# Attention output product and the first router's logits cut in four pieces over the steps; attention tokens of groups 5 to 7 transposed by DMA

## The diff under test

The output product of a group is issued in four pieces of one tile each (two pieces in group 1), at steps named by `out_steps`, and its reader waits for all four. The 16 matmuls of the first router's logits, four at a time at steps 49, 54, 61 and 62 before, are issued at steps 48, 49, 50 and 55. The tokens of groups 5, 6 and 7 are no longer transposed by TensorE: GpSimd writes them as four blocks of 128 columns into `xs4`, with one more copy, and SyncE's queue transposes them by DMA into `XT`, which has four buffers now. GpSimd splits a group's tokens one turn earlier. On VectorE `add_attention` and `centre2` come later in the group, and `squares2` one group later.

```diff
-GATE_STEPS = (8 * (NG - 2) + 1, 8 * (NG - 2) + 6, 8 * (NG - 1) + 5, 8 * (NG - 1) + 6)
+GATE_STEPS = tuple(8 * (NG - 2) + t for t in (0, 1, 2, 7))
+TURNED = 5
-        XT = sb("XT", [128, 3, TG], F16)
+        XT = sb("XT", [128, 4, 4, 128], F16)
+        xs4 = sb("xs4", [128, 2, 4, 128], F16)
...
+            def x_turn(g):
+                sp.wait_ge(xs_pool, g)
+                sp.wait_ge(s_mm, 8 * (g - 3))
+                sp.dma_start_transpose(XT[:, g % 4], xs4[:, g % 2].rearrange("p t c -> p (t c)")).then_inc(xt_in[g % 2], 16)
...
             for g in range(3, NG):
+                if TURNED <= g + 1 < NG:
+                    x_turn(g + 1)
                 send(g, 0)
                 read_back(g - 1, 1)
                 send(g, 1)
                 read_back(g, 0)
                 if 4 <= g < NG - 1:
                     x2_turn(g - 4)
+            x2_turn(3)
             read_back(NG - 1, 1)
-            for g in range(3, NG - 1):
+            for g in range(4, NG - 1):
                 x2_turn(g)
...
-            def attn_out(g):
+            def attn_out(g, tiles):
                 pe.wait_ge(z_cp, 4 * g + 4)
-                for t in range(4):
+                for t in tiles:
...
-                last.then_inc(ao_mm, 1)
+                last.then_inc(ao_mm, len(tiles))
...
+            def out_steps(g):
+                return {1: (6, 7), NG - 2: (3, 4, 5, 6), NG - 1: (2, 3, 5, 6)}.get(g, (3, 5, 6, 7))
...
-                if t == (2 if g == 1 else 1) and 1 <= g < NG - 2:
+                if t == (2 if g == 1 else 1) and 1 <= g < TURNED - 2:
                     x_transpose(g + 2)
...
-                if t == (6 if g == 1 else 3) and g >= 1:
-                    if g + 2 < NG:
+                if g >= 1 and t in out_steps(g):
+                    first_tile = out_steps(g).index(t) * 4 // len(out_steps(g))
+                    if first_tile == 0 and g + 2 < TURNED:
                         pe.wait_ge(xt_cp, g + 3)
-                    else:
+                    elif first_tile == 0:
                         pe.wait_ge(h2_done, g - 1)
-                    attn_out(g - 1)
+                    attn_out(g - 1, range(first_tile, first_tile + 4 // len(out_steps(g))))
...
             for g in range(2, NG):
                 z_take(g - 1, 3)
-                if g + 2 < NG:
+                if g + 2 < TURNED:
                     x_take(g + 2)
-                if g == 2:
-                    squares2(0)
                 if g + 2 < NG:
                     y_take(g + 2, 0)
+                squares2(g - 2)
                 z_take(g, 0)
                 if g + 2 < NG:
                     y_take(g + 2, 1)
-                add_attention(g - 1)
-                centre2(g - 1)
                 z_take(g, 1)
                 if g == NG - 1:
                     gate_logits(0)
+                    add_attention(g - 1)
+                    centre2(g - 1)
                 z_take(g, 2)
-                squares2(g - 1)
+                if g < NG - 1:
+                    add_attention(g - 1)
+                    centre2(g - 1)
             z_take(NG - 1, 3)
+            squares2(NG - 2)
             gate_softmax(0)
...
+            def split_columns(g, full):
+                done = 2 * TURNED - 2 + 3 * (g - TURNED)
+                pairs = xs4[0:P, g % 2, :, 0:2 * R].rearrange("p t (f r) -> p t f r", r=2)
...
+                v.tensor_copy(pairs[:, :, :, 0], full).then_inc(xn_pool, 1)
...
+                v.tensor_tensor(pairs[:, :, :, 1], full, pairs[:, :, :, 0], ALU.subtract).then_inc(xn_pool, 1)
...
+                v.tensor_copy(xs4[0:P, g % 2, :, 2 * R:4 * R], xs4[0:P, g % 2, :, 0:2 * R]).then_inc(xs_pool, 1)
...
             for g in range(1, NG):
-                if 5 <= g + 3 < NG:
-                    split_rows(g + 3)
+                if 5 <= g + 4 < NG:
+                    split_rows(g + 4)
                 norm2(g - 1)
```

More of the change, by code:

```diff
@@ L214, in build @@
         x2t_in = [sem("x2t_in0"), sem("x2t_in1")]
+        xt_in = [sem("xt_in0"), sem("xt_in1")]
+        xs4_pad = sem("xs4_pad")
         w1_split, gate_mm, gate_dve, gate_act, b3_hi = (
@@ L252, in x2_ready, with x_ready @@
                 eng.wait_ge(x2t_in[g % 2], 16 * len([n for n in range(g % 2, g + 1, 2) if n not in BY_PE]))
+        def x_ready(eng, g):
+            if g < TURNED:
+                eng.wait_ge(xt_cp, g + 1)
+            else:
+                eng.wait_ge(xt_in[g % 2], 16 * ((g - TURNED) // 2 + 1))
         def x2_cols(g):
@@ L431, in y_project @@
             def y_project(g, k):
-                pe.wait_ge(xt_cp, g + 1)
+                x_ready(pe, g)
                 if g == 1 and k == 0:
@@ L442, in y_project @@
                 for i in range(4):
-                    last = mm(ps[R * i:R * i + R, y_bank(g, k), 0:TG], scoreP[:, k, 8 * i:8 * i + 8, :].rearrange("p f m -> p (f m)"), XT[:, g % 3, :],
+                    last = mm(ps[R * i:R * i + R, y_bank(g, k), 0:TG].rearrange("p (t n) -> p t n", t=4),
+                              scoreP[:, k, 8 * i:8 * i + 8, :].rearrange("p f m -> p (f m)"), XT[:, g % 4, :, 0:P],
                               start=True, stop=True)
@@ L457, in y_part @@
                 slot = 4 * (p % 2) + 2 * (p // 2)
-                mm(ps[:, bank, cols], scoreW[:, slot:slot + 2].rearrange("p h f r -> p (h f r)"), XT[:, 0, cols],
+                tiles = slice(0, 4) if b is None else slice(2 * b, 2 * b + 2)
+                mm(ps[:, bank, cols].rearrange("p (t n) -> p t n", n=P),
+                   scoreW[:, slot:slot + 2].rearrange("p h f r -> p (h f r)"), XT[:, 0, tiles, 0:P],
                    start=True, stop=True).then_inc(yd_mm, 1)
@@ L468, in scores @@
                 if g == 0:
-                    key = (2 * bb + cj) * P
                     for i in range(2):
@@ L475, in scores @@
                                 last = mm(ps[0:P, 2 * (n % 2) + j, i * TB:(i + 1) * TB],
-                                          XT[F * j:F * j + F, 0, key:key + P],
+                                          XT[F * j:F * j + F, 0, 2 * bb + cj, 0:P],
                                           YS[F * j:F * j + F, 0, 2 * pair + hl, bb * TB:(bb + 1) * TB],
@@ L484, in scores @@
                         last = mm(ps[k0:k1, 2 * (n % 2) + j, 0:TG].rearrange("p (h n) -> p h n", h=2),
-                                  XT[:, g % 3, (2 * bb + cj) * P + k0:(2 * bb + cj) * P + k1],
+                                  XT[:, g % 4, 2 * bb + cj, k0:k1],
                                   YS[:, g % 3, 4 * half + 2 * j:4 * half + 2 * j + 2, bb * TB:(bb + 1) * TB],
@@ L723, in _ @@
             pe.wait_ge(h2_done, NG - 1)
-            attn_out(NG - 1)
+            attn_out(NG - 1, range(4))
             for e in range(3, E + 1):
@@ L898, in x_take @@
                 dve.wait_ge(xt_mm, g + 1)
-                if g >= 3:
-                    dve.wait_ge(s_mm, 8 * (g - 2))
-                v.tensor_copy(XT[:, g % 3, :].rearrange("p (t n) -> p t n", t=4),
+                if g >= 4:
+                    dve.wait_ge(s_mm, 8 * (g - 3))
+                v.tensor_copy(XT[:, g % 4, :, 0:P],
                               half_bank(7 if g else 1, 128, 4)[:, :, 0:P]).then_inc(xt_cp, 1)
@@ L928, in z_take @@
                 if g >= 2:
-                    dve.wait_ge(ao_mm, g - 1)
+                    dve.wait_ge(ao_mm, 4 * g - 4)
                 v.tensor_copy(ZS[:, g % 2, half, bb * TB:(bb + 1) * TB],
@@ L934, in add_attention @@
                 rows = slice(4 * g, 4 * g + 4)
-                dve.wait_ge(ao_mm, g + 1)
+                dve.wait_ge(ao_mm, 4 * g + 4)
                 dve.wait_ge(mirrored, 2)
@@ L1365, in _ @@
             v.memset(x2s[:], 0.0).then_inc(x2s_pad, 1)
+            v.memset(xs4[:], 0.0).then_inc(xs4_pad, 1)
             pool.wait_ge(half_set, 1)
@@ L1380, in split_rows @@
                 high, low, full = parts(rows)
+                if g >= TURNED:
+                    split_columns(g, full)
+                    return
                 pool.wait_ge(xn_pool, 2 * g - 1)
@@ L1384, in split_rows @@
                 v.tensor_tensor(low, full, high, ALU.subtract).then_inc(xs_pool, 1)
+            def split_columns(g, full):
+                done = 2 * TURNED - 2 + 3 * (g - TURNED)
+                pairs = xs4[0:P, g % 2, :, 0:2 * R].rearrange("p t (f r) -> p t f r", r=2)
+                if g == TURNED:
+                    pool.wait_ge(xs4_pad, 1)
+                if g >= TURNED + 2:
+                    x_ready(pool, g - 2)
+                pool.wait_ge(xn_pool, done + 1)
+                v.tensor_copy(pairs[:, :, :, 0], full).then_inc(xn_pool, 1)
+                pool.wait_ge(xn_pool, done + 2)
+                v.tensor_tensor(pairs[:, :, :, 1], full, pairs[:, :, :, 0], ALU.subtract).then_inc(xn_pool, 1)
+                pool.wait_ge(xn_pool, done + 3)
+                v.tensor_copy(xs4[0:P, g % 2, :, 2 * R:4 * R], xs4[0:P, g % 2, :, 0:2 * R]).then_inc(xs_pool, 1)
             def norm2(g):
```

## The program it belongs to

```python
h = tokenizer(x)                       # (16, 250-odd windows, 64), symmetric in the 64 bins
h = h + attn(layernorm(h))             # 8 heads, keys and queries inside one signal
h = h + ffn(layernorm(h))              # 4 experts, top 2, and a shared MLP

def attn(q_input):                     # b=16, s=windows, f=64, h=8
    q, k, v = (q_input.reshape(b * s, f) @ W for W in (Wq, Wk, Wv))   # each (b, s, f, h)
    qkt = einsum('bifh,bjfh->bijh', q, k)
    attn = sigmoid(qkt * SCALE)
    wv = einsum('bijh,bjfh->bifh', attn, v)
    return relu(wv.reshape(b * s, f * h) @ Wo)

gates = softmax(x @ gW + gb)           # the router; top 2 of 4, then softmax of those two
```

## Where the time went without the edit

| | before |
|---|---|
| median of 3 runs | 160.98 us |
| the profiled execution's own time | 159.91 us |
| its span | 158.1 us |
| TensorE busy | 147.6 us (93%) |
| ScalarE busy | 117.5 us (74%) |
| VectorE busy | 111.9 us (71%) |
| GpSimd busy | 55.5 us (35%) |
| mean granted TensorE clock, share of full speed | 0.978 |

### Its profile

One profiled execution on the slowest core, in us unless ns is written; L12 is line 12 of the kernel. 1 busy time (PEld: TensorE's weight loads), 2 busy tenths in 40 slices (PEclk: granted clock), 3 DMA queues, 4 the chain that ended last, 5 costly groups with the idle time before them and its releaser, 6 DMA issues.

```text
span 158.1 us, 6710 instructions
## 1 busy us (share of the span) xinstructions
PE 147.6 (93%) x2856; PEld 86.6 (55%) x2856; DVE 111.9 (71%) x281; ACT 117.5 (74%) x163; POOL 55.5 (35%) x102
## 2 busy tenths in 40 slices
PE   7998786999998999999999999999999999999971
PEld 2477422454565667564745545453566477476571
DVE  2597998998777667658683435789568987878661
ACT  3698883977977897969789797679738867848520
POOL 7000019696798774562617162436100000000000
PEclk9999758999999999999999999999999999999999
DMA  4480000265796684946585705010000010000112
GB/s 121 103 255 0 4 0 0 67 196 117 225 261 186 198 230 133 295 75 214 148 262 160 173 4 37 0 37 0 6 4 21 15 36 24 15 26 12 37 32 69
DMA packets 16722, 15.02 MB, mean 95 GB/s; under 512 B 4780, under 2 KB 15952, under 8 KB 16628
## 3 DMA queue, kind: packets, MB, share of 16 engines
q1 hardware_dynamic: 15924, 13.99, 33.1%
q10 hardware_dynamic: 768, 0.59, 1.2%
HBM read 9.06 MB, written 4.60 MB: 86 GB/s over the span
## 4 chain that ended last, share of the span: by engine, by line
PE 78%; ACT 7%; DVE 7%; POOL 4%; issue 2%; POOLq 0%; DVEq 0%
PE ps L502 17%; PE ps L484 16%; PE ps L610 9%; PE ps L626 9%; PE ps L513 5%; PE ps L668 4%; PE ps L636 3%; PE ps L690 2%; PE ps L711 2%; PE ps L354 2%; ACT area L1236 2%; PE ps L443 2%; PE ps L539 1%; PE ps L475 1%; ACT square L1234 1%
## 5 line engine op out<-in xcount | busy, mean ns | idle before, releaser
L1301 ACT ACTIVATE probs<-ps 125x1000 f32<-125x1000 f32 x64 | 61.4, 1008 | 11.0 <-PE ps L484 7.8
L502 PE MATMUL ps<-probs,xn 124*32 124x250 f32 (+1 forms) x512 | 39.9, 375 | 0.4 <-ACT probs L1301 0.3
L484 PE MATMUL ps<-YS,XT 128*32 128x500 f16 x448 | 35.6, 376 | 0.5 <-issue 0.4
L1319 ACT ACTIVATE area<-ps,wf 128x500 f32<-128x500 f32 x32 | 21.1, 672 | 7.6 <-PE ps L610 7.6
L502 PEld LDWEIGHTS ps<-probs,xn 124*32 124x32 f32 (+1 forms) x512 | 16.5, 109 | 12.4 <-issue 2.0
L930 DVE COPY ZS<-ps 128x250 f32<-128x250 f32 x32 | 13.0, 414 | 11.7 <-PE ps L502 11.6
L1333 ACT ACTIVATE area<-ps,wf 128x500 f32<-128x500 f32 x20 | 13.5, 677 | 4.7 <-PE ps L636 2.4
L484 PEld LDWEIGHTS ps<-YS,XT 128*32 128x32 f16 x448 | 10.9, 96 | 10.5 <-ACT probs L1301 3.9
L626 PE MATMUL ps<-area,wf 128*64 128x500 f32 x64 | 16.3, 584 | 0.0
L911 DVE CAST YP<-ps 128x500 f16<-128x500 f32 x14 | 9.5, 677 | 8.2 <-PE ps L443 8.2
L610 PE MATMUL ps<-X2T,w1h 128*64 128x500 f16 x64 | 12.5, 381 | 0.0
(11 more groups left out here) (170 smaller groups left out, 258.8 us busy)
## 6 DMA issues: line engine op xcount, KB each, us to landing
YS<-y_stage SPq DMA_DIRECT2D x28, 250.0 KB, 3.8
y_stage<-YP SPq DMA_DIRECT2D x10, 250.0 KB, 3.0
tower_out<-res SPq DMA_DIRECT2D x7, 124.0 KB
wf<-wf_in SPq DMA_DIRECT2D x1, 648.0 KB, 5.8
y_stage<-YP SPq DMA_DIRECT2D x5, 125.0 KB, 4.2
wa<-wa_in SPq DMA_DIRECT2D x1, 512.0 KB, 5.0
y_stage<-YP ACTq DMA_DIRECT2D x3, 125.0 KB, 3.9
ch<-ch_in SPq DMA_DIRECT2D x1, 160.0 KB, 4.9
```

Of the source, the lines that this page charges most:

```text
L484: last = mm(ps[k0:k1, 2 * (n % 2) + j, 0:TG].rearrange("p (h n) -> p h n", h=2), XT[:, g % 3, (2 * bb + cj) * P + k0:(2 * bb + cj) * P + k ...
L502: last = mm(ps[R * hh:R * hh + R, 4 + bb, half * TB:(half + 1) * TB], xn[0:keys, 4 * g + 2 * bb + cj, :], probs[0:keys, n % 3, hh, :], sta ...
L1301: fn(probs[:, n % 3].rearrange("p (j h) n -> p j (h n)", j=2), ps[0:P, 2 * (n % 2):2 * (n % 2) + 2, 0:TG], ACT.Sigmoid, scale=SCORE_SCALE) ...
L1319: fn(H1[:, g % 2, e, :], ps[:, n % 3, 0:TG], ACT.Relu, bias=wf[:, WF["b1"][0] + e:WF["b1"][0] + e + 1]).then_inc(l1_act, 1)
```

## Timing with the edit

Run time went down by 1.1%.

The changed kernel takes 159.04 us (median of 6 runs, 157.68 to 160.46) against 161.15 us for the kernel before; the ratio is 0.9891, 95% interval 0.9845 to 0.9937. By the ratio that is 1.1% or 1.75 us faster. The executions of each kernel spread over about 3 us (one of the kernel before, at 241.57 us, stands alone), so a half per cent between two kernels is about as fine as timing resolves here. The profiled execution took 159.83 us, 0.8 us over the median, with a span of 157.9 us beside 158.1 before; the traces have to be compared stretch by stretch, not by their spans.

What follows compares the result with a forecast made beforehand. Plain attention steps were taken as bound by ScalarE, steps with the output product by TensorE. The pieces' 1.3 and 0.4 us and the transposes' 0.65 us sum to -2.35 us, giving 158.6 us, from 157.2 to 160.7.

Steps and rivals of the forecast that it cites:

- the largest term of the sum: Attention steps: output product in four pieces of about 0.22 us gains 1.3 us over groups 2 to 5, 0.4 in the last two.
- merely has room: GpSimd's extra work and the later residual and layer norm fit, as the logits first want FFN tokens at the sixth group.
- the lump: A group's 0.9 us output product in one step, which the few buffers can't even out: 0.2 to 0.9 us lost a group.
- the distances of 9.29 and 8.86 us between products: Spacing of output product starts, set against 8.35 us of work a group; the second also holds 0.33 us of router logits.
- the forecast's sum of TensorE's work: One group: 6.8 us of steps, 0.9 output product, 0.43 projections and 0.22 token transposes, 8.35 us in all.
- bound by ScalarE: Plain attention steps: a sigmoid takes 1.00 us against about 0.85 for TensorE; steps with the product are TensorE's, about 1.75 us.
- The transposes taken from TensorE: Three token transposes lie on TensorE's path; taking them off gives 3 x 0.22 = 0.65 us.
- The rival, that they delay the projections' way through DRAM: DMA transposes hold SyncE's queue 1.28 us each; if scores wait, 3.9 us lost, 162.5 us; slower by over 1%: 0.08.
- 0.4 us of the pieces' gain: Last two groups: the pieces still gain 0.4 us, though three logit steps there hold 1.18 us.

## Afterwards

### Why the time came out where it was forecast, and the reasons did not

The forecast was 158.6 us and 159.04 us was measured, with the direction right. That the number came out is luck: the largest term of the sum, 1.7 us for the pieces, was several times too large, and a part of the change that had been priced at nothing made up for it.

**The main cause is VectorE's order.** In the changed kernel VectorE adds the residual and prepares the layer norm later in a group, behind the copies that empty TensorE's banks. The forecast said that this merely has room and gave it nothing. Put alone into the kernel before, the new order gives a ratio of 0.9891 (0.9831 to 0.9952), the same estimate as for the whole change (0.9891, 0.9845 to 0.9937). In the changed kernel with the product whole and all transposes on TensorE it makes the difference between 0.9934 (0.9888 to 0.998) and 1.0062 (1.0025 to 1.01), two intervals that don't meet. The way it acts is in the rows: the residual, a sum and the centring, three operations of 0.41 to 0.43 us, stood ahead of a copy of 0.4 us that empties the bank which TensorE's mix needs. That mix started 0.64 us after the scores instead of 0.42, and four groups took 35.62 us instead of 34.69. The rows show 0.93 us. The timing says 1.75 us with an interval of 0.8 to 2.7 us, so the rows stand at its lower end, and whether there is more is open. A rival to a part of it are TensorE's pauses without a wait (last section), which differ from program to program: with the order alone they came to 1.90 us in the profiled execution against 0.75 us before, so they don't make its gain there; with the product whole and all transposes on TensorE they came to 1.53 us with the old order and to none with the new, so they may hold some of that difference. No run separates them. The same order is also what lets the fourth piece come as late as step 7, since the residual now waits there.

**The output product in four pieces** was to give 1.7 us, as 0.2 to 0.9 us a group were put down to the lump. That step failed: the distances of 9.29 and 8.86 us between products were read as the lump's loss over 8.35 us of work. Both also held VectorE's late copy (some 0.25 us). The first held a pause of TensorE without a wait as well, 0.34 us as the profile shows it and 0.56 us against the neighbouring distance of 8.73 us. The second was set against the wrong work: no transposes and only one of the two projections fall into it, so with the logits its work is 8.24 us and not 8.68, and it lost 0.6 us rather than 0.2. With the new order and the product whole, a group took 8.49 us in two of three; in pieces it took 8.35 us, the forecast's sum of TensorE's work to the hundredth. The lump costs 0.14 us a group. By timing the pieces gave 0.2% (0.9934 to 0.9916 without the DMA transposes, 0.991 to 0.9891 with them), which is 0.3 us and less than the intervals resolve.

**ScalarE was not the limit over a group.** The forecast took the 1.00 us that a sigmoid lasts for its pace, and so held every step without a product to be bound by ScalarE. But two sigmoids in the kernel before took 1.90 to 1.92 us together and three took 2.79 us, so one can start 0.90 us after the other. By that pace ScalarE needs 7.2 us for the eight sigmoids of a group, TensorE 8.35. In a bare step of scores and mix, 0.85 us of TensorE's work, ScalarE is still the slower by 0.05 us. An engine with some 1.1 us to spare in a group can be idle for 0.73 us behind each product and make it up: with the product whole again and all else changed, that idle time was back and the ratio was 0.991 (0.9872 to 0.9948). The Trainium skill, "Perfetto Trace Analysis", section "Per-instruction lifecycle: what the profiler-reported window actually captures", says that the reported end of a ScalarE instruction is the acknowledgement of its last write; these rows agree in that the windows are longer than the distance between starts.

**The transposes taken from TensorE** were to give 0.65 us. In pieces, a group without one took 8.18 us from first piece to first piece, against 8.35 us with one. With the product whole the rows show less, 8.43 and 8.47 us without against 8.49 and 8.50 us with, as each of these two products took some 0.14 us longer; why is not shown. With the pieces in place, adding them moved the ratio from 0.9916 to 0.9891, with the product whole from 0.9934 to 0.991: 0.25% or 0.4 us both times, again less than the intervals. The size is plausible and not shown. The rival, that they delay the projections' way through DRAM by 1.28 us each (3.84 us, put down as 3.9), did not come about: each held the queue for 1.21 to 1.32 us, and the weight loads of the changed kernel stalled on that data once, for 0.3 us, on a transfer issued 6.7 us before the first new transpose. Such stalls vary from kernel to kernel (1.1 us in the trace with neither pieces nor DMA transposes, 1.4 us with the product whole, 1.9 us with the logits at their old steps), but all of them save 0.3 us are waits for transfers issued before the first new transpose, so they can't be laid to the transposes.

**The logits' steps** had no price of their own; the forecast gave the last two groups 0.4 us of the pieces' gain in spite of them. With them at their old places the changed kernel's ratio was 0.9903 (0.9859 to 0.9946) instead of 0.9891: no effect that can be told. The rows agree: from the sigmoid behind group 5's product to the end of the last sigmoid, the kernel with the order alone and the logits at their old steps took 21.30 us, the one with the product whole, TensorE's transposes and the new steps 21.31 us, and the kernel before 21.56 us.

So the parts don't add up: the order alone is worth as much as everything together, and with the pieces and transposes both out and the rest in, only 0.9934 was measured. Either the intervals hide this, or the rest (the logits' steps, GpSimd's earlier split, the fourth buffer, the clearing of `xs4`) costs some of it. The old order with that rest at 1.0062 points the same way, and so do the starts: in the profiled executions the first sigmoid began at 27.92 us in the kernel before and at 27.76 with the order alone, but at 28.06 to 28.79 in the six kernels with the rest. No run took these apart.

### What to carry to other kernels

An engine that empties the banks for TensorE works its queue in order: put the copies that a matmul waits for ahead of work that nobody needs soon, and look at the start of that matmul, not at the engine's busy share (71% here). Take an engine's pace from the distance between starts in an unbroken series, not from the length of one instruction. And when a change has several parts, run the one that the forecast calls harmless by itself.

### What the hardware showed that was not expected

- TensorE pauses in the middle of a run of matmuls, with no wait in the profile: in the kernel before for 0.41 us at 49.40 and 0.34 us at 69.06, with VectorE's order alone 0.11 us at 44.61, 1.45 us at 49.59 and 0.34 us at 69.87, with the old order in the kernel with the product whole and TensorE's transposes 1.01 and 0.52 us, in the changed kernel 0.46, 0.60 and 0.16 us, in the changed kernel with only the product whole 0.19 and 0.32 us, and with only the logits at their old steps 0.19 and 1.06 us. Two traces, with the pieces and with the product whole, both with all transposes on TensorE and the new order, show none of them. With spans of these sizes a single profile can't rank two kernels that are 1% apart.
- What the pauses wait for can be read from the same traces, though no run was made to test it. Each trace lists 22 or 23 transfers of 16384 bytes of the kind "instruction" on queue q8. Counted in order of their starts, TensorE's matmuls and weight loads go on after the 14 pauses found in six traces at record 961, 1217, 2241, 2753 or 3009 (the first is record 0), all of them multiples of 256 apart. At each of them TensorE goes on 1.25 to 1.58 us after the end of the transfer that belongs to it by rank, the third to record 961, the fourth to 1217 and so on. With the order alone, for instance, it ended at 49.74 us and the matmuls went on at 51.04. At all 173 places that lie a multiple of 256 records from these, in all eight traces, no record starts less than 1.23 us after its transfer has ended. So a pause is a block of TensorE's instructions that came late; why these transfers start as late as they do is not shown.
- The Trainium skill, "Runtime: NRT & Kernel Launch", section "Instruction fetch mechanics", says that a sequencer fetches its instructions in blocks through a DMA queue of its own, and that the cost of a block is mostly hidden. The transfers on q8 agree with the first; the second did not hold here, where single blocks cost up to 1.45 us.
- Sigmoids of 125 x 1000 elements last 1.00 us each and start 0.90 us apart.
